# Wide attention's first steps through six PSUM banks with clears on VectorE; feed-forward with GpSimd's adds of squares between two powers, and its setup reordered

### What does this kernel compute?

```python
# second block: feed-forward, 128 -> 512 -> 128
h = jnp.einsum('btd,hd->bth', x, absmean(W_fc))      # absmean: weights rounded to -1, 0, 1 by their mean size
h = jax.nn.gelu(h, approximate=False)
h = layernorm(h, ln_w, ln_b)                         # over the 512 hidden features
return jnp.einsum('bth,dh->btd', h, absmean(W_proj))

# third block: causal attention, 16 heads of 64
q = jnp.einsum('bsd,hde->bhse', x, Wq)               # k and v likewise
scores = jnp.einsum('bhse,bhte->bhst', q, k)         # causal mask, / sqrt(64)
attn = jax.nn.softmax(scores, axis=-1)
out = jnp.einsum('bhst,bhte->bhse', attn, v)
y = x + heads @ Wo                                   # then a layernorm with gamma and beta
```

### What does the change do?

In the feed-forward, GpSimd's first add of squares (`add_halves`) is issued between the power of the hidden norm and the power of the output norm, the second add after both; before, both adds came after both powers. The setup is reordered: statistics of turn 0 ahead of the rounding, the rounding by a fused compare-and-subtract, the gain and offset columns later, the first hidden-feature matmul no longer behind the folded weight (the first down-projection is instead), and folding after `up(0)`.

In the wide attention's `before` part, VectorE clears `wide_q` and `wide_k`, after the first norm. The steps go through banks 7, 2 and 3 in rotation, q and k of pairs 0 and 1 first; the values of pairs 0 to 2 and the first turned maxima go through banks 4, 5 and 6. The row maxima of pair 0 are taken, and placed, ahead of those of pair 1 and ahead of the placing of pair 2.

```diff
@@ -753,14 +753,17 @@
 
         @block.gpsimd
         def _(pool):
+            def add_halves(t):
+
+                pool.wait_ge(squared.sem, squared.at(t, FC))
+                nc.gpsimd.tensor_tensor(half_sums[:, :, :], squares[:, 0:2, :], squares[:, 2:4, :], ALU.add).then_inc(
+                    halves_added.sem, 1)
+
             def add_squares(t):
 
-                pool.wait_ge(squared.sem, squared.at(t, FC))
+                pool.wait_ge(halves_added.sem, halves_added.at(t, 1))
                 if t >= 2:
                     pool.wait_ge(squares_summed.sem, squares_summed.at(t, -1))
-                nc.gpsimd.tensor_tensor(half_sums[:, :, :], squares[:, 0:2, :], squares[:, 2:4, :], ALU.add).then_inc(
-                    halves_added.sem, 1)
-                pool.wait_ge(halves_added.sem, halves_added.at(t, 1))
                 nc.gpsimd.tensor_tensor(square_sums[:, t % 2, :], half_sums[:, 0, :], half_sums[:, 1, :],
                                         ALU.add).then_inc(squares_added.sem, 1)
 
@@ -771,6 +774,9 @@
                     norm.power(nc, pool, t + 2)
                 if t:
                     norm_h.power(nc, pool, t - 1)
+                if t < BATCH:
+                    add_halves(t)
+                if t:
                     norm_y.power(nc, pool, t - 1)
                 if t < BATCH:
                     add_squares(t)
@@ -782,27 +788,31 @@
             for i, weight in enumerate(raw):
                 nc.vector.tensor_reduce(row_sums[:, i:i + 1], weight, AX.XY, ALU.add,
                                         apply_absolute_value=True).then_inc(setup.sem, 1)
-            for f in range(FC):
-                nc.vector.tensor_scalar(gain_cols[:, f, :], core.ones[:, :], core.ln_w[:, f:f + 1], None, ALU.mult)
-            for f in range(FC):
-                last = nc.vector.tensor_scalar(offset_cols[:, f, :], core.ones[:, :], core.ln_b[:, f:f + 1], None,
-                                               ALU.mult)
-            last.then_inc(columns_ready.sem, 1)
-            dve.wait_ge(sums_spread.sem, 1)
-            for i, sign in enumerate((0.5, -0.5)):
-                nc.vector.tensor_scalar(threshold[:, :, i], PS[:, 0, 0:2], sign / (D * FF), sign * 1e-6, ALU.mult,
-                                        ALU.add).then_inc(setup.sem, 1)
-            dve.wait_ge(setup.sem, 4)
-            for i, weight in enumerate(raw):
-                flat = weight.rearrange("p a d -> p (a d)")
-                nc.vector.tensor_scalar(above[:, i, :], flat, threshold[:, i, 0:1], None, ALU.is_gt)
-                last = nc.vector.tensor_scalar(below[:, i, :], flat, threshold[:, i, 1:2], None, ALU.is_lt)
-            last.then_inc(setup.sem, 1)
-            dve.wait_ge(setup.sem, 5)
-            nc.vector.tensor_tensor(above[:, :, :], above[:, :, :], below[:, :, :], ALU.subtract).then_inc(
-                weights_ready.sem, 1)
             chain = Chain(dve, link_signal, 0)
             link = chain.link
+
+            def round_weights():
+
+                dve.wait_ge(sums_spread.sem, 1)
+                for i, sign in enumerate((0.5, -0.5)):
+                    nc.vector.tensor_scalar(threshold[:, :, i], PS[:, 0, 0:2], sign / (D * FF), sign * 1e-6, ALU.mult,
+                                            ALU.add).then_inc(setup.sem, 1)
+                dve.wait_ge(setup.sem, 4)
+                for i, weight in enumerate(raw):
+                    nc.vector.tensor_scalar(below[:, i, :], weight.rearrange("p a d -> p (a d)"), threshold[:, i, 1:2],
+                                            None, ALU.is_lt).then_inc(setup.sem, 1)
+                for i, weight in enumerate(raw):
+                    dve.wait_ge(setup.sem, 5 + i)
+                    nc.vector.scalar_tensor_tensor(out=above[:, i, :], in0=weight.rearrange("p a d -> p (a d)"),
+                                                   scalar=threshold[:, i, 0:1], in1=below[:, i, :], op0=ALU.is_gt,
+                                                   op1=ALU.subtract).then_inc(rounded_w.sem, 1)
+
+            def spread_columns():
+
+                for columns, values in ((gain_cols, core.ln_w), (offset_cols, core.ln_b)):
+                    for f in range(FC):
+                        last = nc.vector.tensor_scalar(columns[:, f, :], core.ones[:, :], values[:, f:f + 1], None, ALU.mult)
+                last.then_inc(columns_ready.sem, 1)
 
             def x_of(t):
                 return lambda c: X[:, t * TILES + c, :]
...
@@ -856,10 +866,12 @@
                     last = nc.vector.tensor_tensor(x_of(t)(c), x_of(t)(c), y_norm[:, c, :], ALU.add)
                 link(last)
 
-            for t in range(2):
-                norm.statistics(nc, link, x_of(t), 1e-5)
-                apply_norm(t)
-            fold_weights()
+            norm.statistics(nc, link, x_of(0), 1e-5)
+            round_weights()
+            apply_norm(0)
+            norm.statistics(nc, link, x_of(1), 1e-5)
+            spread_columns()
+            apply_norm(1)
             for t in range(BATCH + 2):
                 if t + 2 < BATCH:
                     norm.statistics(nc, link, x_of(t + 2), 1e-5)
@@ -867,16 +879,19 @@
                     add_y(t - 2)
                 if t + 2 < BATCH:
                     apply_norm(t + 2)
+                if t == 0:
+                    fold_weights()
                 if 0 < t <= BATCH:
                     hidden_statistics(t - 1)
                     read_y(t - 1)
 
         @block.scalar
         def _(act):
-            act.wait_ge(turned_w.sem, 1)
-            nc.scalar.activation(w_up[:, :], PS[:, 1, :], ACT.Copy)
-            nc.scalar.activation(w_down[:, :, :].rearrange("p a d -> p (a d)"), PS[:, 2, :], ACT.Copy).then_inc(
-                weights_ready.sem, 1)
+            def keep_weight(i):
+
+                act.wait_ge(turned_w.sem, i + 1)
+                kept = w_down[:, :, :].rearrange("p a d -> p (a d)") if i else w_up[:, :]
+                nc.scalar.activation(kept, PS[:, DOWN + i, :], ACT.Copy).then_inc(weight_kept.sem, 1)
 
             def keep_xt(t):
                 act.wait_ge(xt_summed.sem, xt_summed.at(t, 1))
@@ -896,10 +911,13 @@
                 act.wait_ge(gelu_done.sem, gelu_done.at(t, f + 1))
                 nc.scalar.activation(squares[:, f, :], hidden[:, t % 2, f, :], ACT.Square).then_inc(squared.sem, 1)
 
+            keep_weight(0)
             keep_xt(0)
-            keep_xt(1)
+            keep_weight(1)
             for t in range(BATCH):
                 gelu(t, 0)
+                if t == 0:
+                    keep_xt(1)
                 for f in range(1, FC):
                     gelu(t, f)
                     square(t, f - 1)
@@ -913,20 +931,22 @@
             pe.wait_ge(setup.sem, 2)
             nc.tensor.matmul(PS[:, 0, 0:2], core.ones[:, :], row_sums[:, :], start=True, stop=True).then_inc(
                 sums_spread.sem, 1)
-            pe.wait_ge(weights_ready.sem, 1)
-            for i in range(2):
+
+            def turn_weight(i):
+
+                pe.wait_ge(rounded_w.sem, i + 1)
                 for a in range(FC):
-                    last = nc.tensor.transpose(PS[:, 1 + i, a * P:(a + 1) * P], above[:, i, a * P:(a + 1) * P],
+                    last = nc.tensor.transpose(PS[:, DOWN + i, a * P:(a + 1) * P], above[:, i, a * P:(a + 1) * P],
                                                ident[:, :])
-            last.then_inc(turned_w.sem, 1)
+                last.then_inc(turned_w.sem, 1)
 
             def fold_weights():
 
                 pe.wait_ge(columns_ready.sem, 1)
-                pe.wait_ge(weights_ready.sem, 2)
+                pe.wait_ge(weight_kept.sem, 2)
                 for i, columns in enumerate((gain_cols, offset_cols)):
                     for f in range(FC):
-                        last = nc.tensor.matmul(PS[:, 0, i * D:(i + 1) * D], columns[:, f, :], w_down[:, f, :],
+                        last = nc.tensor.matmul(PS[:, FOLD, i * D:(i + 1) * D], columns[:, f, :], w_down[:, f, :],
                                                 start=f == 0, stop=f == FC - 1)
                 last.then_inc(folded.sem, 1)
 
...
                     elif f == 0:
-                        pe.wait_ge(centred_ready.sem, 1)
+                        pe.wait_ge(weight_kept.sem, 1)
...
                 if t:
                     pe.wait_ge(y_read.sem, y_read.at(t, 0))
+                else:
+                    pe.wait_ge(centred_ready.sem, 1)
...
+            turn_weight(0)
+            turn_weight(1)
             turn_tokens(0)
-            fold_weights()
-            turn_tokens(1)
             for t in range(BATCH + 1):
                 if t < BATCH:
                     up(t)
+                if t == 0:
+                    turn_tokens(1)
+                    fold_weights()
                 if t:
                     down(t - 1)
                     sum_squares(t - 1)
...
-    def before(self):
-
-        steps = [("norm", 0), ("xn", 0), ("xt", 0)]
```

(129 more changed lines are left out.)

### Where does the old version spend its time?

How to read it: one execution, slowest core, us unless ns; L and a number is a source line. 1 busy time by engine, 2 the same in 40 slices (tenths; PEclk the granted TensorE clock), 3 DMA queues, 4 the chain that set the end, 5 groups by cost and what they waited for, 6 DMA issues and landing times. The chain is left out here.

```text
span 2397.5 us, 42312 instructions
## 1 busy us (share of the span) xinstructions
PE 2001.9 (83%) x12666; PEld 1003.6 (42%) x12666; DVE 1711.3 (71%) x3959; ACT 1051.5 (44%) x1981; POOL 653.8 (27%) x1136
## 2 busy tenths in 40 slices
PE   4687888868468988888898989848999999979996
PEld 2344444435334544444444445332333333237774
DVE  5566777757637787777777777858888888834666
ACT  1454555534224333434343433404666666644342
POOL 0122222225515454445454545510000000000000
PEclk8899999978769999999999999978999999999998
DMA  4200000000022222222222212100000000000000
GB/s 96 67 10 12 10 11 11 11 1 1 1 60 61 62 59 53 64 55 54 51 66 53 66 48 58 41 9 10 10 11 10 9 1 9 10 1 5 9 9 14
DMA packets 91745, 71.85 MB, mean 30 GB/s; under 512 B 22240, under 2 KB 89440, under 8 KB 91616
## 3 DMA queue, kind: packets, MB, share of 16 engines
q1 hardware_dynamic: 91616, 70.25, 11.9%
HBM read 8.60 MB, written 2.10 MB: 4 GB/s over the span
## 5 line engine op out<-in xcount | busy, mean ns | idle before, releaser
L498 ACT ACTIVATE last_probs<-banks 128x512 f32<-128x512 f32 x512 | 282.3, 594 | 158.4 <-PE banks L661 156.3
L1566 ACT ACTIVATE wide_probs<-banks 128x512 f32<-128x512 f32 (+1 forms) x384 | 200.9, 524 | 336.7 <-PE banks L1666 335.2
L372 DVE TENSOR_REDUCE last_neg_max<-banks 128x2 f32<-128x1024 f32 x256 | 309.4, 1221 | 51.8 <-PE banks L567 47.7
L1415 DVE TENSOR_REDUCE wide_neg_max<-banks 128x1 f32<-128x128 f32 (+3 forms) x512 | 229.4, 470 | 70.2 <-PE banks L1588 68.5
L498 ACT ACTIVATE first_probs<-banks 128x512 f32<-128x512 f32 (+1 forms) x384 | 190.2, 523 | 198.7 <-PE banks L661 197.8
L372 DVE TENSOR_REDUCE first_neg_max<-banks 128x2 f32<-128x256 f32 (+3 forms) x256 | 204.2, 822 | 85.6 <-PE banks L571 83.8
L1430 DVE RECIPROCAL wide_inverse<-banks 128x128 f32<-128x128 f32 x256 | 241.4, 946 | 8.8 <-PE banks L1611 8.6
L1666 PE MATMUL banks<-wide_q,wide_k 128*128 128x512 bf16 (+3 forms) x1024 | 205.6, 304 | 8.8 <-DMA wide_q<-wide_max_t 7.4
L661 PE MATMUL banks<-last_q_alone,last_qkt 128*128 128x512 bf16 x512 | 174.7, 386 | 15.3 <-ACT last_probs L498 7.5
L1600 PE MATMUL banks<-wide_probs,wide_v 128*64 128x512 f32 (+3 forms) x1024 | 181.8, 455 | 2.7 <-POOL wide_probs L1390 2.7
L567 PE MATMUL banks<-last_qkt,last_q_alone 128*128 128x512 bf16 x512 | 158.8, 393 | 16.3 <-DVE last_neg_max L372 10.0
(11 more groups left out here) (275 smaller groups left out, 3694.0 us busy)
## 6 DMA issues: line engine op xcount, KB each, us to landing
wide_q<-wide_part_high SPq DMA_DIRECT2D x128, 128.0 KB, 2.4
wide_k<-wide_part_high SPq DMA_DIRECT2D x256, 64.0 KB, 2.0
wide_q<-wide_part_low SPq DMA_DIRECT2D x128, 64.0 KB, 2.0
wide_k<-wide_part_low SPq DMA_DIRECT2D x128, 64.0 KB, 2.0
first_q_alone<-first_qkt SPq DMA_DIRECT2D x28, 128.0 KB, 2.6
last_q_alone<-last_qkt SPq DMA_DIRECT2D x28, 128.0 KB, 2.6
first_q_alone<-first_max_t SPq DMA_DIRECT2D x128, 2.0 KB
wide_q<-wide_max_t SPq DMA_DIRECT2D x128, 2.0 KB
```

The costliest lines, as they stand in the source:

```text
L372: nc.vector.tensor_reduce(s.neg_max[:, g, c, 2 * half:2 * half + 2], PS[:, bank:bank + 2, 0:keys], AX.X, ALU.max, negate=True).then_inc(s. ...
L498: nc.scalar.activation(s.probs[:, n % KEPT * GH + j, 0:width], PS[:, ST + j % 2, 0:width], ACT.Exp, scale=scale).then_inc(s.exp_done.sem, 1)
L1415: nc.vector.tensor_reduce(s.neg_max[:, p, c, a:a + 1], PS[:, n % 2, 0:P * (c + 1)], AX.X, ALU.max, negate=True).then_inc(s.row_max.sem, 1)
L1566: nc.scalar.activation(s.probs[:, sub, 0:width], PS[:, ST + i % 2, 0:width], ACT.Exp, scale=scale).then_inc(s.exp_done.sem, 1)
```

### How fast was the old version?

| what | us |
|---|---|
| median of the timed runs | 2397.23 |
| the profiled execution's own time | 2399.25 |
| its span | 2397.5 |
| busy: PE / VectorE (DVE) / ScalarE (ACT) / GpSimd (POOL) | 2001.9 / 1711.3 / 1051.5 / 653.8 |
| last write of tokens by the first attention starts | 524.98 |
| feed-forward: first hidden-feature matmul (L948) starts | 542.53 |
| feed-forward: last write of tokens starts | 642.28 |
| wide attention: first matmul of its first turn (L1666) starts | 699.20 |
| granted TensorE clock, 520-540 / 560-580 / 580-600 / 640-660 / 680-700 | 0.50 / 0.83 / 0.83 / 0.50 / 0.59 |

### What did the forecast say?

The prediction took serial chains in the feed-forward, where VectorE sets the turn, and at the wide attention's start to lie on the path to the end: 2397.2 - 12 - 18 = 2367 us, range 2357 to 2379.

### Faster or slower?

New time over old: 0.9836, so faster.

The kernel after the change takes 2357.18 us, the median of 4 runs (2350.18 to 2359.9), against 2397.34 us before (median of 4 runs, 2391.93 to 2401.58). The ratio is 0.9836, with a 95% interval of 0.9817 to 0.9856: about 40 us, 1.6%, faster. The profiled execution has a span of 2348.4 us and is the fastest of the four.

What follows compares the result with a forecast made beforehand.

Steps and rivals of the forecast that it cites:

- both terms of the sum: Feed-forward, 12 us saved (turns 8, setup 4), and the wide attention's start, 18 us saved.
- The feed-forward's turns, forecast at 8 us: Feed-forward: the stall of about 2 us beside the first add goes, the second's stays; 8 us over some seven turns.
- an allowance for TensorE at half clock: Feed-forward turn put at 10.2 to 11 us, since PE alone has 9 us of work at full clock, more at half.
- The step that the first add would not hold up the reading of y: Feed-forward: the moved first add falls beside VectorE's reading of y and its statistics, taken not to be held up.
- its strongest risk: Moved add holds up reading y 2.35 us per turn; with slower VectorE clears and late pair 2, 2406 us; slower: 0.01.
- The setup, forecast at 4 us: Feed-forward setup: first hidden-feature matmul can start 7 us sooner, but folding comes back behind it; 4 us saved.
- the folding was put at the 0.50 clock: Feed-forward setup: PE's folding work, behind the first hidden-feature matmul, runs at the 0.50 clock, leaving 4 us of gain.
- The wide attention's start, forecast at 18 us: Wide attention: clears off GpSimd, three banks and early pair 0 maxima bring the first turn sooner; 18 us saved.
- The 8.28 us named for them: Wide attention's start: the first norm waits 8.28 us behind the clears on GpSimd.
- The first turn was put 35 to 38 us after the block's start: Wide attention: first turn at 35 to 38 us, from 55.5 after the first clear, less some wait for pair 2's placing.
- pair 0 was said to be placed about 24 us sooner: Wide attention's start: with three banks, q and k run back to back at 2.07 us each; pair 0 placed 24 us sooner.
- The wait of 2.99 us named for the staging bank: Wide attention's start: k's weight load waits 2.99 us for the staging bank, one of nine such steps.

### Why the prediction held, and where its sizes were off

The measured time, 2357.18 us against 2397.34 before (ratio 0.9836, interval 0.9817 to 0.9856), lies at the lower edge of the predicted range of 2357 to 2379; 2367 was named as the likeliest. Direction and places were right. The gain was 40 us where 30 were forecast, as both terms of the sum were sized too small. That the range still held is in part luck: the median lies 0.2 us inside it, and the four timed runs go from 2350.18 to 2359.9 us.

**The main cause.** Two serial chains on the path to the end became shorter. In the feed-forward, GpSimd's two adds of squares ran back to back and held up two VectorE steps that set the turn: the instruction that adds epsilon to the variances took 2.15 us in place of 0.17, the norm of y 2.06 in place of 1.11. Moved between two powers, the first add (2.36 us) fell beside VectorE's reading of y, which it doesn't hold up, and the second now holds up the variance instruction alone (1.08 us); the full turn went from 12.00 to 9.97 us. With this move alone in the kernel before, the stretch from the first to the eighth turn's hidden statistics took 68.0 us in place of 80.7, and the kernel 2382.67 us against 2398.42. At the start of the wide attention, 21.4 us went; with that part alone the kernel took 2378.09 us. The feed-forward's new setup order adds 4.2 us, read from the traces of before and after; it was not run alone. The five traces with the old order show 29.7 to 29.8 us from the first attention's end to the first hidden statistics, the two with the new one and nothing added 25.5.

**The feed-forward's turns, forecast at 8 us, measured at 12.7.** The mechanism was the forecast one: the stall beside the first add goes, the one beside the second stays. It is shown from both sides. The move alone gives the 12.7 us, and not by the clock: a turn of the kernel before took 12.00 us at a granted clock of 0.96 and at 0.75 alike, one with the move 10.34 us at 0.83. And an extra add put where GpSimd was idle stretched VectorE's adds to the tokens from 0.90 to 2.59 us and the turn by 1.71 us, though it delayed nothing in GpSimd's queue. Two sizes were off. First, the turn was put at 10.2 to 11 us, with an allowance for TensorE at half clock. That allowance was too large: the clock was 1.00 in every window of 10 us from 540 to 600 us, and where it fell to 0.83 over a turn, in the run with the move alone, VectorE waited only 0.28 us for TensorE. Secondly, seven turns were counted alike, at about 1.1 us each. The four full ones gained 2.03 us each on average. The next two, which have no front norm left, gained 2.16 (10.9 to 8.75 us): there the norm of y had stood beside both adds, 4.26 us from its start to the next step's, and now takes 2.10. The last gained only 0.31, as TensorE bound it (10.60 us, with a 1.88 us wait of VectorE for it).

**The step that the first add would not hold up the reading of y** was an assumption in the prediction and its strongest risk. It held: 1.13 us beside the add, and the statistics behind it ran at their usual 0.87 us while the add was still on. The reason given, that statistics ran at full speed beside GpSimd's clears, was thin: the clears are another operation, and beside the first of them the variance instruction of the same norm took 2.12 us in place of 0.17. So the reason covered the statistics alone, and that the reading of y would pass as well was luck. When the held-up instructions were rewritten in the very form of the reading of y, they were still held up (2.14 and 2.15 us, turn 12.1 us), so the form doesn't decide. The reading of y takes one operand from PSUM; that this is what lets it pass was not tested by a run in which only that was changed. The Trainium skill, page "SBUF — State Buffer", section "Who interferes with whom", says that a VectorE instruction with two SBUF inputs contends with a GpSimd instruction that reads SBUF, that one with at most one SBUF input outside the two-port modes doesn't, and that the later one waits for the whole of the earlier. The rows agree on all three: 2.14 us for four elements a partition with two SBUF inputs, and 2.59 us for the adds to the tokens; 1.13 us, unchanged, for the reading of y; and the four-element instruction ended at 577.71 us, the add beside it, begun 0.24 us earlier, at 577.68. The one-source form of the kernel before was held up as well (2.15 us); whether it ran in such a mode no row here shows.

**The setup, forecast at 4 us, measured at 4.2.** The first hidden-feature matmul started 8.1 us sooner, counted from the first attention's end (17.55 against 9.46 us), but its eight instructions then took 5.53 us at a granted clock of 0.66, against 3.67, and the folding now stands behind them; as forecast, about half came back. One step was off: the folding was put at the 0.50 clock. It ran at 1.00, and took 1.8 us in place of 3.4; it was the first turn's own matmuls that met the low clock.

**The wide attention's start, forecast at 18 us, measured at 21.4.** The clears were right: the norm waits 1.12 us in place of 8.28, and the clears alone gave 8.6 us. The 8.28 us named for them left out the variance instruction, held up beside the first clear for 2 us more, so the norm began 9.1 us sooner. VectorE clears 128x4096 bf16 in a row of 1.76 us, the next clear beginning 2.14 us after it began, where GpSimd took 3.51; VectorE had nothing else to do then. The first turn was put 35 to 38 us after the block's start, less some waiting for pair 2's placing; its first scores came after 29.1 us, and the wait cost 5.25. One step of the reasoning was plainly wrong: pair 0 was said to be placed about 24 us sooner. It was placed 9.7 us sooner (issue of its last transfer 24.8 us after the block's first statistics before, 15.1 after), 9.1 of it by the clears. What came 27 us sooner are its maxima (issue at 53.1 against 25.7 us), since they no longer stand behind three pairs' projections and pair 1's row maxima. The wait of 2.99 us named for the staging bank was that of a weight load; the matmuls themselves stood idle for 1.41 us there. With one staging bank put back and the rest of the change kept, the start took 39.4 us in place of 35.2, so the rotation gave only 4.2 us; the other 8.6 of the 12.8 beside the clears belong to the order and to the banks of their own for values and maxima.

**What the prediction did not count** is what executions differ by. The two profiled spans are 49 us apart, not 40, because 4.3 us in the untouched first attention and 7.0 us in the untouched turns of the wide attention fell the same way. With the whole wide change and the old feed-forward those turns took 858.65 us, with neither part changed 859.76, in a kernel in which only the form of the feed-forward's norms was changed 853.86, and with both parts changed 852.75. They have nothing to do with the change.

### What carries over to other kernels?

When a short VectorE instruction shows ten times its usual duration, move the GpSimd instruction beside it next to VectorE work that isn't held up (here: reading PSUM, and statistics); where VectorE sets the turn, the gain per turn can be read off beforehand as the excess of the rows (1.98 us here; 2.03 was measured). A gap of GpSimd is no free place if VectorE's critical steps run there. In a start-up chain, find what the first turn needs last (here pair 0's maxima) and send it first; more buffers helped less, and what now comes last (pair 2) is the next wait.

### What did the runs show of the hardware that was not expected?

- A hold-up lasts until the GpSimd instruction ends, however short the one held up: four elements a partition, 0.17 us alone, took 2.15 us beside an add of 2.35, 1.08 beside one of 1.27 and 2.12 beside a clear of 3.51, and ended within 0.03 us of each.
- A VectorE add of two SBUF operands in four instructions went from 0.90 to 2.59 us beside a GpSimd add; in the kernel before, only one-source instructions were held up.
- Setting 2x2048 bf16 to one took 1.80 us on GpSimd and 1.76 on VectorE, as long as VectorE's clear of 128x4096 bf16, which the trace shows as 128x2048 of uint32. The Trainium skill, page "VectorE: DVE Perf Modes", section "Zero memsets can be issued as uint32 (trn2)", says that a memset takes one cycle per element whatever the type, and that a zero one may be issued at four bytes an element. The rows agree in that 2048 elements took 1.76 us in either type, and the two clears to zero began 2.14 us apart, 1.04 ns an element.
- The ten transfers of a pair take 6.5 us to issue on their queue (649.52 to 656.00 us for pair 2 in the kernel after), 0.59 to 0.68 us each, and it was this that TensorE waited for, until 657.46.
- Chains that VectorE sets repeat closely (the full turns of the unchanged feed-forward took 11.97 to 12.0 us in all three traces that have them), while the first attention's end lay between 519.84 and 529.91 us in the eight traces, with the same code.
